# A new order of the pieces of the attention and feed-forward stage on TensorE, ScalarE and VectorE

### Which function is being tuned?

```python
def _L1_attn_ref(x, w_kv_down, w_kv_up, w_q, w_out):       # x is the pooled input, 64 wide heads, 16 of them
    kv = (x @ w_kv_down) @ w_kv_up
    k, v = (kv[..., :HD], kv[..., HD:])
    q = (x @ w_q).reshape(Bx, Tx, N_HEAD, HEAD_SIZE)
    att = jnp.einsum('bqhd,bkhd->bhqk', q, k) * scale
    att = jnp.where(causal, att, -jnp.inf)
    att = jax.nn.softmax(att, axis=-1)
    y = jnp.einsum('bhqk,bkhd->bqhd', att, v)
    return y.reshape(Bx, Tx, HD) @ w_out

def _L1_ffn_ref(x, w1, w2):                                # quantized: |values| to 8 bits, weights to -1, 0, 1
    h = jax.nn.gelu(_bitlinear(x, w1), approximate=False)
    return _bitlinear(h, w2)

x = x + _L1_attn_ref(_L1_cond_ref(x, ...), ...)            # _L1_cond_ref: pooling under a softmax
x = x + _L1_ffn_ref(_L1_cond2_ref(x, ...), ...)            # _L1_cond2_ref: one matrix for each batch
return x
```

### What was edited?

Four lists are written in a new order: those for slots -1 and 7 and the one for the slots between, on TensorE, ScalarE and VectorE. No piece of work that the output needs is added or left out, and the lists of GpSimd and of the ending stay. Slot 7 of TensorE also gets 4, 9 and 2 unread matmuls (the warm tokens), where it had none; in the list of the slots between, warm:5 and warm:3 do nothing, as they act for the last batch alone, and that has its own list, and warm:l2 acts in slot 8, as before.

```diff
--- before.py
+++ after.py
@@ -2255,21 +2255,21 @@
 OWN_SLOTS = dict(
     gp={7: "norm:l7 norm:0 norm:1 norm:2 norm:3 norm:4 norm:5 norm:6"},
     pe={-2: "fold",
-        -1: """pturn x2t pool at q:0 k:0 q:1 k:1 score:n0 q:2 k:2 q:3 score:n1 k:3 v:0 score:n2 v:1 turn:n0 S score:n3 V:n2
-           turn:n1 V:n3""",
-        7: """score:4 turn:2 o2 score:5 turn:3 turn:4 fx values:0 score:6 turn:5 fc score:7 values:1 turn:6 fqturn
-           turn:7 values:2 fu:0 turn:8 turn:9 fu:1 turn:10 values:3 turn:11 fq2turn values:4 turn:12 turn:13
-           values:5 turn:14 turn:15 values:6 fd values:7"""},
+        -1: """pturn pool q:0 k:0 x2t q:1 score:n0 at k:1 S score:n1 q:2 k:2 q:3 score:n2 v:0 k:3 score:n3
+           turn:n0 v:1 turn:n1 V:n2 V:n3""",
+        7: """score:4 turn:2 o2 score:5 turn:3 values:0 fx turn:4 score:6 fc turn:5 values:1 turn:6 values:2 turn:7
+           fqturn fu:0 turn:8 score:7 turn:9 fu:1 values:3 turn:10 values:4 turn:11 warm:4 turn:12 warm:9 turn:13
+           values:5 warm:2 fq2turn turn:14 turn:15 values:6 fd values:7"""},
     act={-2: "exps",
-        -1: """pexp fold pturned x2t at q:0 q:1 k:1 q:2 prob:n0 prob:n1 q:3 prob:n2 k:3 v:0 prob:n3""",
-        7: """v:l1 prob:4 prob:5 prob:6 yturned:l7 prob:7 V:2 V:3 prob:8 turned:1 prob:9 turned:3 prob:10 fx prob:11 yturned:0
-           prob:12 prob:13 turned:5 yturned:1 fqturned turned:7 fg:0 fg:1 yturned:2 turned:9 prob:14 yturned:3 prob:15
-           turned:11 yturned:4 turned:13 yturned:5 turned:15 yturned:6""",
+        -1: "pexp fold pturned q:0 x2t q:1 at k:1 prob:n0 prob:n1 q:2 q:3 prob:n2 prob:n3 v:0 k:3",
+        7: """v:l1 prob:4 prob:5 prob:6 yturned:l7 prob:7 V:2 prob:8 turned:1 prob:9 fx turned:3 yturned:0 prob:10
+           prob:11 turned:5 yturned:1 prob:12 prob:13 yturned:2 fqturned turned:7 fg:0 fg:1 turned:9 V:3 yturned:3
+           prob:14 yturned:4 turned:11 prob:15 yturned:5 turned:13 turned:15 yturned:6""",
         8: "yturned:l7"},
     dve={-2: "",
-        -1: """comb:l0 pnorm levels pool k:0 tt:n0 tt:n1 k:2 comb tt:n2 inv:n0 tt:n3 tt:n4 tt:n5 inv:n1 pmax tt:n6 turned:n0""",
-        7: """tt:7 tt:8 inv:2 tt:9 x3 turned:2 inv:3 inv:4 tt:10 tt:11 turned:4 tt:12 tt:13 fc fq turned:6 tt:14 inv:5 tt:15
-           turned:8 inv:6 fq2:0 fq2:1 fq2:2 turned:10 inv:7 norm:7 turned:12 fq2turned turned:14 fo"""})
+        -1: "pnorm comb:l0 pool levels k:0 tt:n0 tt:n1 tt:n2 tt:n3 k:2 pmax inv:n0 tt:n4 tt:n5 inv:n1 comb tt:n6 turned:n0",
+        7: """tt:7 tt:8 inv:2 turned:2 tt:9 x3 tt:10 tt:11 inv:3 turned:4 tt:12 tt:13 fc inv:4 fq turned:6 inv:5
+           turned:8 inv:6 tt:14 tt:15 fq2:0 turned:10 fq2:1 fq2:2 turned:12 inv:7 norm:7 fq2turned turned:14 fo"""})
 ENDING = dict(
     gp="",
     pe="""o2:0 o2:1 fx:0 o2:2 fc:0 fx:1 fc:1 warm:2 fqturn:0 fu:0 fqturn:1 fu:1 warm:8
@@ -2279,19 +2279,19 @@
 ATT_GP = """
 norm:l7 norm:0 norm:1 norm:2 gather:0 norm:3 norm:4 norm:5 norm:6 gather:1"""
 ATT_PE = """
-score:4 o2 turn:2 turn:3 values:0 score:5 fx pturn turn:4 values:1 score:6 turn:5 pool turn:6 fc values:2 score:7
-turn:7 q:0 warm:l2 k:0 q:1 fqturn values:3 score:n0 turn:8 x2t fu:0 turn:9 fu:1 k:1 turn:10 q:2 values:4 score:n1 at
-turn:11 q:3 k:2 fq2turn turn:12 turn:13 values:5 score:n2 S warm:5 k:3 turn:14 v:0 turn:15 values:6 score:n3 warm:3 fd
-turn:n0 v:1 V:n2 V:n3 turn:n1 values:7"""
+score:4 turn:2 o2 pturn score:5 turn:3 values:0 fx turn:4 warm:l2 pool score:6 fc turn:5 values:1 turn:6 q:0
+score:7 turn:7 k:0 values:2 turn:8 turn:9 fqturn q:1 fu:0 score:n0 values:3 fu:1 k:1 turn:10 turn:11 
+x2t q:2 warm:5 turn:12 score:n1 values:4 q:3 k:2 at turn:13 score:n2 values:5 v:0 fq2turn k:3 S
+turn:14 turn:15 score:n3 values:6 v:1 turn:n0 fd values:7 warm:3 turn:n1 V:n2 V:n3"""
 ATT_ACT = """
-v:l1 prob:4 prob:5 yturned:l7 pexp turned:1 prob:6 V:2 turned:3 V:3 yturned:0 prob:7 fx prob:8 pturned prob:9
-yturned:1 turned:5 prob:10 prob:11 prob:12 yturned:2 q:0 turned:7 prob:13 q:1 yturned:3 fqturned fg:0 fg:1 turned:9
-x2t k:1 q:2 yturned:4 prob:14 turned:11 at prob:15 q:3 yturned:5 prob:n0 turned:13 prob:n1 prob:n2 v:0 k:3 turned:15
-prob:n3 yturned:6"""
+pexp yturned:l7 v:l1 prob:4 prob:5 turned:1 prob:6 V:2 V:3 prob:7 prob:8 prob:9 pturned yturned:0 fx turned:3
+prob:10 prob:11 turned:5 q:0 prob:12 yturned:1 prob:13 turned:7 yturned:2 fqturned turned:9 q:1 fg:0 fg:1 yturned:3
+prob:14 x2t q:2 k:1 prob:15 yturned:4 turned:11 q:3 prob:n0 at prob:n1 turned:13 yturned:5 prob:n2 k:3
+turned:15 prob:n3 v:0 yturned:6"""
 ATT_DVE = """
-tt:7 inv:2 pnorm tt:8 tt:9 x3 turned:2 tt:10 tt:11 inv:3 turned:4 tt:12 tt:13 turned:6 fc pool fq tt:14 inv:4 inv:5
-k:0 tt:15 turned:8 inv:6 tt:n0 tt:n1 fq2:0 fq2:1 tt:n2 turned:10 fq2:2 tt:n3 comb k:2 inv:7 turned:12 tt:n4 tt:n5
-fq2turned inv:n0 pmax turned:14 tt:n6 turned:n0 fo inv:n1"""
+tt:7 pnorm tt:8 inv:2 tt:9 turned:2 x3 comb inv:3 tt:10 tt:11 inv:4 pool turned:4 fc tt:12 tt:13 turned:6 fq inv:5
+tt:14 k:0 tt:15 inv:6 turned:8 tt:n0 tt:n1 turned:10 fq2:0 fq2:1 tt:n2 tt:n3 inv:7 fq2:2 turned:12 k:2 tt:n4 inv:n0
+tt:n5 pmax fq2turned turned:14 fo tt:n6 inv:n1 turned:n0"""
 
 
 PE_ORDER = """
```

### What did one profiled run look like?

How to read it: one execution, slowest core, us unless ns; L and a number is a source line. 1 busy time by engine, 2 the same in 40 slices (tenths; PEclk the granted TensorE clock), 3 DMA queues, 4 the chain that set the end, 5 groups by cost and what they waited for, 6 DMA issues and landing times.

```text
span 1332.3 us, 20364 instructions
## 1 busy us (share of the span) xinstructions
PE 1262.0 (95%) x5620; PEld 721.0 (54%) x5621; DVE 1117.4 (84%) x1625; ACT 1019.5 (77%) x2553; POOL 1099.9 (83%) x645
## 2 busy tenths in 40 slices
PE   8899999999999999999999899989999999999997
PEld 4344443343343343343344346679996676777765
DVE  3999999999999999999999998765656566766665
ACT  4878888888888888888888889543337778887884
POOL 5799999999999999999999999554536877756571
PEclk8999999999999999999999999999999999999998
DMA  5664274364274264274264274413421000000000
GB/s 184 252 269 159 118 288 169 117 272 168 105 293 172 108 273 179 93 293 185 95 272 190 82 285 112 152 52 97 110 47 38 9 22 21 18 17 18 9 8 10
DMA packets 49356, 178.50 MB, mean 134 GB/s; under 512 B 15688, under 2 KB 33292, under 8 KB 40700
## 3 DMA queue, kind: packets, MB, share of 16 engines
q1 hardware_dynamic: 46988, 172.74, 33.8%
q0 software_dynamic: 2272, 4.66, 1.5%
HBM read 169.71 MB, written 16.52 MB: 140 GB/s over the span
## 4 chain that ended last, share of the span: by engine, by line
PE 37%; DVE 27%; issue 17%; ACT 11%; POOL 5%; SPq 1%; DMA 1%; DVEq 1%; POOLq 0%; ACTq 0%
DVE h L1532 18%; DVE h L1513 5%; PE banks L461 5%; ACT banks L1494 5%; PE banks L891 4%; PE banks L818 4%; POOL h L1538 4%; PE banks L865 3%; PE banks L470 3%; PE banks L758 2%; PE banks L775 2%; PE banks L906 2%; PE banks L1567 2%; PE banks L795 2%; ACT L1365 2%
## 5 line engine op out<-in xcount | busy, mean ns | idle before, releaser
L1538 POOL TENSOR_TENSOR h<-h,Cb 128x1024 f32<-128x1024 f32 (+2 forms) x166 | 580.1, 3520 | 9.1 <-DVE h L1532 8.6
L1532 DVE TENSOR_TENSOR_SCAN h<-banks,h 128x1024 f32<-128x1024 f32 x256 | 569.0, 2273 | 5.9 <-ACT banks L1494 4.6
L1494 ACT ACTIVATE banks<-dt,A_cur 128x255 f32<-128x255 f32 x1024 | 424.0, 462 | 75.1 <-DVE h L1532 72.3
L1567 PE MATMUL banks<-h,ident 128*128 128x512 f32 x1024 | 471.5, 600 | 5.7 <-DVE yz L1576 1.7
L1567 PEld LDWEIGHTS banks<-h,ident 128*128 128x128 f32 x1024 | 186.6, 190 | 242.0 <-issue 197.2
L1513 DVE TENSOR_TENSOR h<-Bb,banks 128x1024 f32<-128x1024 f32 (+2 forms) x101 | 199.9, 1997 | 0.5
L1519 POOL TENSOR_TENSOR h<-Bb,u 128x1024 f32<-128x1024 f32 (+1 forms) x50 | 183.1, 3665 | 1.9 <-DVE xs L1435 1.8
L857 POOL TENSOR_SCALAR Cb<-Cb,h 128x128 f32<-128x128 f32 x124 | 97.1, 799 | 39.2 <-DVE h L841 39.2
L857 POOL TENSOR_SCALAR h<-h 128x128 f32<-128x128 f32 (+1 forms) x128 | 95.2, 762 | 40.0 <-DVE h L841 39.9
L1321 PE MATMUL banks<-xn,wF 128*128 128x512 f32 x256 | 115.9, 605 | 2.2 <-ACT xn L1313 2.2
L1321 PEld LDWEIGHTS banks<-xn,wF 128*128 128x128 f32 x256 | 48.4, 192 | 65.5 <-issue 62.3
(11 more groups left out here) (379 smaller groups left out, 1987.6 us busy)
## 6 DMA issues: line engine op xcount, KB each, us to landing
Cb<-scrX SPq DMA_DIRECT2D x32, 2048.0 KB, 8.2
Bb<-scrX SPq DMA_DIRECT2D x31, 2048.0 KB, 11.6
by_expert<-in_x SPq DMA_DIRECT2D x15, 576.0 KB, 14.1
h<-in_L_ffn_w SPq DMA_DIRECT2D x2, 2048.0 KB, 8.6
by_expert<-Cb SPq DMA_DIRECT2D x39, 64.0 KB, 1.5
h<-in_conv_w SPq DMA_DIRECT2D x4, 512.0 KB, 4.3
Bb<-scrX SPq DMA_DIRECT2D x2, 1024.0 KB, 5.5
scr<-Cb SPq DMA_DIRECT2D x3, 640.0 KB, 3.0
```

The costliest lines, as they stand in the source:

```text
L1494: m = e.activation(ps_dA[c % 2][:, g, half, 1:S], dts[q][:, half, i * S + 1:(i + 1) * S], ACT.Exp, scale=A_cur[q][:, s:s + 1])
L1532: e.tensor_tensor_scan(chunk(i, c), ps_dA_flat[c % 2], chunk(i, c), 0.0, ALU.mult, ALU.add).then_inc(sem("scan"), 1)
L1538: e.tensor_tensor(h[i][:, rows(cs), :, :], h[i][:, rows(cs), :, :], both(Cb[i], cs), ALU.mult).then_inc(sem("hC"), len(cs))
L1567: m = e.matmul(bank(5), ident[:], h_flat[i][:, s * HALVES * S:(s + 1) * HALVES * S], start=(s == 0), stop=(s == NS - 1))
```

### How fast was the old version?

| what | before |
|---|---|
| time, median of 3 runs | 1333.55 us (1330.44 to 1334.09) |
| profiled execution, own time / span | 1334.09 us / 1332.3 us |
| TensorE (PE) busy | 1262.0 us, 95% |
| VectorE (DVE) busy | 1117.4 us, 84% |
| ScalarE (ACT) busy | 1019.5 us, 77% |
| GpSimd (POOL) busy | 1099.9 us, 83% |
| mean granted TensorE clock | 0.994 of full speed |
| last stage (from 1005 us) | about 327 us |

### What was predicted before the run?

It took TensorE to bound the repeating slots, counting nothing there or in the run-in. Savings of 2.5, 0.8 and 1 us, less 0.8 given back, made about 3.5 us less: 1330.0 us, range 1324.5 to 1335.5.

### What happened to the run time?

The edit cost 0.75% of the run time.

| what | before | after |
|---|---|---|
| time, median | 1332.45 us (1330.44 to 1334.09, 4 runs) | 1342.55 us (1340.78 to 1343.38, 4 runs) |
| profiled execution, own time / span | 1334.09 / 1332.3 us | 1343.27 / 1341.5 us |
| PE busy | 1262.0 us | 1270.0 us |
| DVE, ACT, POOL busy | 1117.4, 1019.5, 1099.9 us | 1114.9, 1019.6, 1100.0 us |

The changed kernel is slower: 1.0075 times the time of before, 95% interval 1.0055 to 1.0094. The other three engines do the same work in nearly the same time (VectorE 2.5 us less, the others within 0.1); TensorE alone is busy for 8 us more.

A forecast was written before the change was run, and what follows sets the result against it.

The forecast's parts named there:

- TensorE is the bound in the repeating slots: Repeating slots: TensorE busy 38.83 of 38.83 us, against ScalarE 31.81, VectorE 25.84 and GpSimd 26.57.
- The new order keeps TensorE's work, so it can only win or lose short waits: Repeating slots: nothing expected, give or take half a microsecond in each of seven slots.
- The run-in counts zero, as TensorE is full there: Run-in: the same work on a full TensorE, so a change of zero.
- In slot 7 the clock's fall goes, and saves 2.5 us: Slot 7, 1307.60 to 1313.04: pieces taking 5.4 us at the fallen clock need about 2.9 at full clock.
- The prediction's other two terms for this slot: Slot 7: values:4 moved into the hole saves 0.8 us; later prob:14 and prob:15 may give back about 0.8.
- Short waits gone elsewhere may bring 1 us: Elsewhere, place not named: short waits that go may save 1 us.
- The strongest way to the other side: Repeating slots: 1 us wait each, seven cost 7 us, less 3 won, about 1337.5; slower by over 0.3% had chance 0.15.

The follow-up runs named there:

- moved pieces: Kernel before, with five full-width pieces in TensorE's repeating-slot list moved from in front of the values and score pair to behind it: 1351.19 us against 1332.17, ratio 1.0146.
- five joins: Changed kernel, with score and values pieces (and at and S) put side by side again at five places in TensorE's repeating-slot list: 1355.99 us (kernel before 1332.42).

### Why was the prediction wrong?

It forecast 1330.0 us, in a range of 1324.5 to 1335.5, against 1333.55 for the kernel before; measured were 1342.55, against 1332.45 before with a fourth run.

The main cause is in the repeating slots (a slot is the stretch for one batch, about 39 us): the new list of TensorE breaks up neighbours of half width. score (64 rows of the array) and values (64 columns) stood side by side, so a slot had 8 blocks, that is runs of narrow matmuls with no full-width piece inside; now it has 14. Each change from full width to narrow and back costs TensorE 0.14 to 0.17 us without a wait named, so a slot grew from 38.83 to 39.86 us, 5.2 us in five slots. In the first slot, slot 0, the same six blocks make an estimated 1 us more. Splitting six such pairs in the kernel before, with the lists of all other engines untouched, gave a slot of 40.42 us, 39.85 without its two named waits; splitting five gave 39.55 with no wait named. With the new lists of the repeating slots alone the kernel took 1340.71 us against 1332.42, with those of the run-in and the last slot alone 1334.07.

The Trainium skill, "TensorEngine Tiling (Array Packing)", section "Key Properties", says that changing the tiling mode, and not just the tile, drains TensorE. The trace fits this for the change between full width and 64 rows or columns: about 0.10 us in front of the block, and 0.05 to 0.10 behind it. From the 64-column to the 64-row piece side by side the trace fits it too: there as well the weight load starts only with its matmul, within 0.01 us, where between pieces of full width it starts about 0.11 us ahead. What such a change costs can't be told by itself, as each of these pieces has a change behind it, side by side or alone, and takes 0.80 or 0.86 us in both cases.

Step by step:

- "TensorE is the bound in the repeating slots": right. It is shown busy for 39.75 of 39.86 us after the change too.
- "The new order keeps TensorE's work, so it can only win or lose short waits": this is the step that failed. It put the change in the repeating slots at nothing, give or take half a microsecond. The same 290 matmuls at the same clock take 1.03 us more in each, because of what stands next to what. A sign of the price stood in the trace before: three transposes take 0.33 us in front of a full-width piece, and 0.42 in front of values.
- "The run-in counts zero, as TensorE is full there": wrong by 4.0 us. Named waits are 0.95 us (the first score piece for the copy of k), 1.35 (pturn, the transposes of the pooling weights, for the copy of v) and 0.52 (q for the pooled input); the six more blocks of slot 0 are an estimated 1.03. Against that stand one block fewer in slot -1 and a wait of 0.20 us that is gone, and about half a microsecond stays unassigned. A full TensorE did not mean that another order would find its data there: slot 0 has no o2 in front of pturn, as the repeating slots have.
- "In slot 7 the clock's fall goes, and saves 2.5 us": the term was of the right size. With the old list and a clock that happened not to fall, in the kernel with five splits, slot 7 took 25.38 us up to the ending against 28.02. But the new list takes 26.71 us at the full clock, 1.3 more than the old one then, so only 1.3 us were won. The prediction's other two terms for this slot, 0.8 won by a values piece moved ahead and 0.8 given back by late exponentials, cancel; measured at equal clock is a loss of 1.3. fq2turn (the transposes of the second rounded activations) starts 22.7 us into the slot in place of 18.8, behind what was moved ahead of it and the 15 unread matmuls, and what follows it takes 4.0 us in place of 6.6.
- "Short waits gone elsewhere may bring 1 us": nothing of the kind shows. The repeating slots had none that is named, and the run-in lost one of 0.20 us and gained the waits above.
- What slot 7 won, the ending lost: the clock fell there, to a mean of 0.59 in 3 us, and the same 16 unread matmuls took 3.00 us for 1.95; the prediction had no term for this. With the new lists of slots -1 and 7 alone the ending ran at 1.00 and took 16.5 us against 17.8, so the fall doesn't come with the list of slot 7 each time.
- The strongest way to the other side was told as a wait of 1 us in each slot, with 1337.5 us. The size of 1 us for a slot was met by luck, through another mechanism, and the run-in was missing in it.

The slot that leads to the last o2 seems not to have got longer (38.05 and 38.00 us), though it has 12 blocks for 8. Part of that is the mark: the old list of slot 7 has a piece of transposes ahead of o2 (0.38 us) that the old repeating list has behind it, so like for like it is 37.67 against 38.00 us. The rest is less than four blocks would make (an estimated 0.6 to 0.7). The slot has no x2t, at or S, as there is no batch to prepare; without x2t's 0.25 us the new order is shorter and its hole of 0.18 us is gone, while in the old order the hole around q:2 grew by as much as x2t had taken.

Open: a kernel with the new order of the other engines and fewer blocks was tried once, and it ran into waits of 2.88 us in a slot, so how much of the loss a better list would give back is not shown.

### What carries over to other kernels?

When matmuls of full width and of 64 or 32 rows or columns share TensorE, count the blocks of narrow ones in its order as well as the work: here each extra block costs about 0.15 us with TensorE shown busy and no wait named, and it is read from the distance between starts, not from busy shares. A list that is full can't be counted on to be reordered for free: ask of each piece what stands in front of it in the first and the last round too, where fillers are missing. A dip of the clock that a list seems to cause or cure may be the run's: compare a second kernel with the same list before putting it into a sum.

### What did the runs show of the hardware that was not expected?

- A change between full-width and narrow matmuls costs 0.14 to 0.17 us for there and back, at the full clock and with TensorE shown busy; at each change of shape, from 64 columns to 64 rows too, the weight load starts with its matmul (1164.85 for 1164.85) and not ahead of it (1163.46 for 1163.57 at one shape; the median is 0.11 us ahead).
- The granted clock after the same wait of about 2.1 us in the same list of slot 7 fell to 0.50 in the kernel before and in the kernels with six splits, with moved pieces and with new repeating lists alone, and stayed at 1.00 in that with five splits: 25.4 us for 28.0 to 28.3. The clock had been 1.00 ahead of it in all of them. What decides it, the runs don't show.
- It fell behind a shorter wait too: with the new repeating lists alone TensorE waited 1.60 us in slot 0, and the next score piece took 1.31 us from start to start for 0.86; the changed kernel waited 1.35 us there and its clock stayed at 1.00.
- With the new list of slot 7 the ending took 17.8 us in the changed kernel and 19.3 in the one with five joins, where the clock fell in it, and 16.5 with the new lists of slots -1 and 7 alone, where it did not.
